# Leaky maxima of x from two ReLUs, right blocks in another order, and a later wait for key copies

## What was changed

Three things are changed. The leaky maximum of x, `p_up`, was one instruction on VectorE for each of four tiles; now ScalarE makes `relu(x)` and `relu(-0.01 x)` and GpSimd subtracts them. In the order of TensorE the narrowest right block (`right(b, 2)`, 128 columns) goes ahead of the other two, and the norms are spread after the first (batch 0) or second (batch 1) tile of the widest one, where before they were spread ahead of its last tile. The wait for the copied keys of batch 1 stands behind the first four matmuls of `first_project`, no longer ahead of them. ScalarE's list is put in a new order to take the new work in.

```diff
--- before.py
+++ after.py
@@ -72,6 +72,9 @@
         p_hi = [sb(f"p_hi{b}", [P, CT, N], F32R) for b in range(B)]
         p_neg_lo = [sb(f"p_neg_lo{b}", [P, CT, N], F32R) for b in range(B)]
         p_mid = [sb(f"p_mid{b}", [P, CT, N], F32R) for b in range(B)]
+
+        x_over = p_slope
+        x_under = [sb(f"x_under{b}", [P, CT, N], F32) for b in range(B)]
 
         main_up = [xyz_sb[b][:, 0:DT // 2, :].rearrange("q t (j c) -> q (t j) c", c=C) for b in range(B)]
         proj = [xyz_sb[b][:, DT // 2:DT, :].rearrange("q t (j c) -> q (t j) c", c=C) for b in range(B)]
@@ -127,6 +130,7 @@
         w_hi_eps_ready = sem("w_hi_eps_ready")
         w_neg_lo_ready = sem("w_neg_lo_ready")
         w_mid_ready = sem("w_mid_ready")
+        x_parts_ready = sems("x_parts_ready", B)
         p_ready = sems("p_ready", B)
         projected = sems("projected", B)
         slope_ready = sems("slope_ready", B)
@@ -148,6 +152,9 @@
 
         block = ctx.enter_context(nc.Block())
 
+
+        RIGHT_ORDER = (2, 0, 1)
+
         def rows(r):
             return slice(r * P, (r + 1) * P)
 
@@ -191,6 +198,13 @@
                 nc.gpsimd.tensor_tensor(p_mid[b][:, t, :], p_hi[b][:, t, :].bitcast(F32),
                                         p_neg_lo[b][:, t, :].bitcast(F32), ALU.add).then_inc(p_mid_ready[b], 1)
 
+            def first_p(b):
+
+                for t in range(CT):
+                    pool.wait_ge(x_parts_ready[b], 2 * (t + 1))
+                    nc.gpsimd.tensor_tensor(p_up[b][:, t, :], x_over[b][:, t, :], x_under[b][:, t, :],
+                                            ALU.subtract).then_inc(p_ready[b], 1)
+
             def add_self(b):
                 for r in range(NT):
                     pool.wait_ge(near_copied[b], r + 1)
@@ -203,6 +217,8 @@
             nc.gpsimd.affine_select(out=ident[:, :], in_=ident[:, :], compare_op=ALU.not_equal, fill=1.0,
                                     base=0, pattern=[[-1, P]], channel_multiplier=1).then_inc(consts_ready, 1)
 
+            first_p(0)
+            first_p(1)
             add_self(0)
             pool.wait_ge(w_hi_ready, W_COUNT)
             pool.wait_ge(w_ninth_ready, W_COUNT)
@@ -250,6 +266,15 @@
                 act.wait_ge(markedT_landed[b][r], 16)
                 nc.scalar.activation(near[b][:, :, rows(r)], markedT[:, b, r, :, :], ACT.Relu,
                                      scale=TAKEN_SCALE, bias=taken_bias[:, 0:1]).then_inc(near_copied[b], 1)
+
+            def first_parts(b, t):
+                act.wait_ge(x_loaded[b], 16)
+                nc.scalar.activation(x_over[b][:, t, :], x_sb[b][:, t, :], ACT.Relu).then_inc(x_parts_ready[b], 1)
+                nc.scalar.activation(x_under[b][:, t, :], x_sb[b][:, t, :], ACT.Relu,
+                                     scale=-SLOPE).then_inc(x_parts_ready[b], 1)
+
+            def high(s):
+                nc.scalar.mul(w_hi[:, s, :, :], w_sb[:, s, :, :], SHRINK / (NEIGHBOURS + 1)).then_inc(w_hi_ready, 1)
 
             def ninth(s):
                 nc.scalar.mul(w_ninth[:, s, :, :], w_sb[:, s, :, :], 1.0 / (NEIGHBOURS + 1)).then_inc(w_ninth_ready, 1)
@@ -292,21 +317,26 @@
                 split_hi(1, 0, s)
 
             copy_norm_row(0)
+            first_parts(0, 0)
+            first_parts(0, 1)
             act.wait_ge(w_loaded, 16 * W_COUNT)
-            for s in range(W_COUNT):
-                ninth(s)
-            for s in range(W_COUNT):
-                nc.scalar.mul(w_hi[:, s, :, :], w_sb[:, s, :, :], SHRINK / (NEIGHBOURS + 1)).then_inc(w_hi_ready, 1)
-            for r in range(1, NT):
-                copy_keyT(0, r)
+            ninth(0)
+            copy_keyT(0, 1)
+            first_parts(1, 0)
+            copy_keyT(0, 2)
+            first_parts(1, 1)
+            copy_keyT(0, 3)
+            high(0)
+            act.wait_ge(consts_ready, 3)
+            make_near(0, 0)
+            high(1)
+            make_near(0, 1)
+            copy_norm_row(1)
+            make_near(0, 2)
+            ninth(1)
             act.wait_ge(w_hi_ready, W_COUNT)
             for s in range(W_COUNT):
                 nc.scalar.mul(w_hi_eps[:, s, :, :], w_hi[:, s, :, :].bitcast(F32), EPS).then_inc(w_hi_eps_ready, 1)
-            act.wait_ge(consts_ready, 3)
-            make_near(0, 0)
-            make_near(0, 1)
-            copy_norm_row(1)
-            make_near(0, 2)
             make_near(0, 3)
             copy_keyT(1, 1)
             seed(1, 0)
@@ -357,15 +387,8 @@
                     key(b, r, rows(r), diag_ps[b][:, rows(r)]).then_inc(diag_keys_made[b], 1)
 
             def right_keys(b, r):
-                dve.wait_ge(right_done[b], r + 1)
+                dve.wait_ge(right_done[b], RIGHT_ORDER.index(r) + 1)
                 key(b, r, slice((r + 1) * P, N), right_ps[b][r]).then_inc(keys_made[b], 1)
-
-            def first_p(b, t):
-
-                dve.wait_ge(x_loaded[b], 16)
-                nc.vector.scalar_tensor_tensor(
-                    out=p_up[b][:, t, :], in0=x_sb[b][:, t, :], scalar=SLOPE, in1=x_sb[b][:, t, :],
-                    op0=ALU.mult, op1=ALU.max).then_inc(p_ready[b], 1)
 
             def nearest(b, r):
                 dve.wait_ge(diag_keys_made[b], r + 1)
@@ -422,16 +445,12 @@
 
             nc.vector.memset(zeros[:, :], 0.0).then_inc(zeros_ready, 1)
             half_norms(0)
-            first_p(0, 0)
-            first_p(0, 1)
             diag_keys(0)
             right_keys(0, 0)
             nearest(0, 0)
             right_keys(0, 1)
             right_keys(0, 2)
             nearest(0, 1)
-            first_p(1, 0)
-            first_p(1, 1)
             nearest(0, 2)
             half_norms(1)
             nearest(0, 3)
@@ -499,13 +518,13 @@
                     mm = nc.tensor.transpose(keyT_ps[b][j][:, rows(r)], keys[b][:, r, rows(j)], ident[:, :])
                 mm.then_inc(keyT_done[b], 1)
 
-            def first_project(b, h):
+            def first_project(b, h, i):
                 pe.wait_ge(p_ready[b], CT)
-                for i in range(HALF):
-                    for t in range(CT):
-                        mm = nc.tensor.matmul(first_proj_ps[b][h][:, i * C:(i + 1) * C], p_up[b][:, t, rows(h * HALF + i)],
-                                              w_ninth[:, 0, t, :], start=(t == 0), stop=(t == CT - 1))
-                mm.then_inc(projected[b], 1)
+                for t in range(CT):
+                    mm = nc.tensor.matmul(first_proj_ps[b][h][:, i * C:(i + 1) * C], p_up[b][:, t, rows(h * HALF + i)],
+                                          w_ninth[:, 0, t, :], start=(t == 0), stop=(t == CT - 1))
+                if i == HALF - 1:
+                    mm.then_inc(projected[b], 1)
 
             def project(b, s, w):
                 def main(h, t, part, weight):
@@ -618,47 +637,52 @@
             for t in range(DT):
                 diag(0, t)
             for t in range(DT):
-                if t == DT - 1:
+                right(0, 2, t)
+            for t in range(DT):
+                if t == 1:
                     pe.wait_ge(consts_ready, 3)
                     spread_norms(0)
                 right(0, 0, t)
             for t in range(DT):
                 right(0, 1, t)
+
             pe.wait_ge(norm_row_copied[0], 1)
-            for t in range(DT):
-                right(0, 2, t)
             transpose_keys(0, 0)
 
             for t in range(DT):
                 diag(1, t)
                 if t in (1, 2):
                     transpose_keys(0, t)
-            for t in range(DT):
-                if t == DT - 1:
+
+            pe.wait_ge(keys_made[0], NT - 1)
+            for t in range(DT):
+                right(1, 2, t)
+            for t in range(DT):
+                if t == 2:
                     spread_norms(1)
                 right(1, 0, t)
-
-            pe.wait_ge(keys_made[0], NT - 1)
             for t in range(DT):
                 right(1, 1, t)
+
             pe.wait_ge(norm_row_copied[1], 1)
-            for t in range(DT):
-                right(1, 2, t)
             transpose_keys(1, 0)
-
-            pe.wait_ge(keyT_copied[1], 1)
 
 
             pe.wait_ge(w_ninth_ready, 1)
             pe.wait_ge(keyT_copied[0], NT - 1)
-            first_project(0, 0)
+            first_project(0, 0, 0)
+
+            pe.wait_ge(keyT_copied[1], 1)
             transpose_keys(1, 1)
             transpose_keys(1, 2)
-            first_project(0, 1)
+            first_project(0, 0, 1)
+            for i in range(HALF):
+                first_project(0, 1, i)
 
             pe.wait_ge(keyT_copied[1], NT - 1)
             for h in range(2):
-                first_project(1, h)
+                for i in range(HALF):
+                    first_project(1, h, i)
             for b in range(B):
                 pe.wait_ge(near_ready[b], NT)
                 pe.wait_ge(lo_ready[b], 2)
```

## The program it belongs to

```
d2 = sq[:, :, None] + sq[:, None, :] - 2.0 * einsum('bdn,bdm->bnm', xyz, xyz)
_, idx = top_k(-d2, 8)
for i in range(NUM_BLOCKS):          # 4, and this twice
    p = where(points >= 0, points, 0.01 * points)
    g = gather(p, idx)
    c = einsum('oi,bin->bon', w_center[i], p)
    gn = einsum('oi,bikn->bokn', w_neighbor[i], g)
    points = (c + gn.sum(axis=2)) / 9 + points
```

## The kernel as it stood

| what | value |
|---|---|
| time, median of 3 | 135.49 us (135.3 to 135.86) |
| the profiled execution's own time | 136.38 us |
| its span in the profile | 134.6 us |
| TensorE busy (PE) | 130.0 us, 97% |
| VectorE busy (DVE) | 94.7 us, 70% |
| ScalarE busy (ACT) | 82.0 us, 61% |
| GpSimd busy (POOL) | 45.6 us, 34% |
| granted TensorE clock | 1.00 |
| chain that ended last | PE 85%, DVE 7%, DMA 4% |

### Its profile

The page is one execution under the profiler, slowest core; times in us unless marked ns, Lnnn a source line. Parts: engine busy times, 40 slices in busy tenths (PEclk is TensorE's granted clock), DMA queues, the critical chain, the costliest instruction groups (busy, mean ns, idle before and its releaser), DMA issues.

```text
span 134.6 us, 2166 instructions
## 1 busy us (share of the span) xinstructions
PE 130.0 (97%) x769; PEld 114.2 (85%) x769; DVE 94.7 (70%) x176; ACT 82.0 (61%) x148; POOL 45.6 (34%) x47
## 2 busy tenths in 40 slices
PE   6999999899999999999999999999999999999992
PEld 1987986788889988998899889889988998899881
DVE  0027999976675987698579857976787778768701
ACT  3005376568658674777568666767676677667740
POOL 2000003496156306530751066025703560364000
DMA  4998041233000000000000000000000000000044
GB/s 131 259 391 310 1 82 39 41 78 78 0 0 5 0 0 2 0 0 0 0 0 0 0 0 0 5 0 0 0 0 0 0 0 0 0 5 0 0 156 156
DMA packets 7318, 5.85 MB, mean 43 GB/s; under 512 B 4624, under 2 KB 5392, under 8 KB 7312
## 3 DMA queue, kind: packets, MB, share of 16 engines
q1 hardware_dynamic: 7312, 5.77, 14.4%
HBM read 3.67 MB, written 1.05 MB: 35 GB/s over the span
## 4 chain that ended last, share of the span: by engine, by line
PE 85%; DVE 7%; DMA 4%; issue 1%; ACT 1%; DVEq 0%; ACTq 0%
PE bank L585 37%; PE bank L513 20%; PE bank L520 10%; PE bank L573 5%; PE bank L506 5%; PE bank L476 4%; DMA xyz_sb<-in_ctx_dram 2%; DVE marked L378 2%; DVE top L376 2%; DMA markedT<-marked 2%; DVE keys L349 2%; PE bank L482 1%; PE bank L596 1%; DVE on_diagonal L343 1%; DVE p_up L366 1%
## 5 line engine op out<-in xcount | busy, mean ns | idle before, releaser
L191 POOL TENSOR_TENSOR p_mid<-p_hi,p_neg_lo 128x512 fp32r<-128x512 f32 x28 | 36.3, 1295 | 52.1 <-DVE p_neg_lo L397 52.1
L585 PE MATMUL bank<-near,proj_hi 128*128 128x512 f32 x108 | 33.4, 390 | 0.0
L585 PE MATMUL bank<-near,proj_lo 128*128 128x512 f32 x108 | 33.3, 389 | 0.0
L397 DVE SCALAR_TENSOR_TENSOR p_neg_lo<-p_hi,p_up 128x512 fp32r<-128x512 f32 x28 | 19.4, 693 | 16.0 <-ACT p_hi L263 15.4
L263 ACT ACTIVATE p_hi<-p_up 128x512 fp32r<-128x512 f32 x28 | 17.7, 633 | 16.9 <-DVE p_up L390 16.9
L585 PEld LDWEIGHTS bank<-near,proj_lo 128*128 128x128 f32 x108 | 20.3, 188 | 4.3
L585 PEld LDWEIGHTS bank<-near,proj_hi 128*128 128x128 f32 x108 | 19.8, 188 | 3.7
L272 ACT CAST proj_hi<-xyz_sb 128x512 fp32r<-128x512 f32 x28 | 17.2, 620 | 8.8 <-DVE xyz_sb L405 8.8
L513 PE MATMUL bank<-w_neg_lo,p_neg_lo 128*128 128x256 f32 x112 | 21.4, 283 | 0.0
L513 PE MATMUL bank<-w_hi,p_hi 128*128 128x256 f32 x112 | 21.4, 283 | 0.0
L390 DVE SCALAR_TENSOR_TENSOR p_up<-bank,p_slope 128x512 f32<-128x512 f32 x28 | 19.2, 687 | 2.5 <-ACT p_slope L259 2.5
(11 more groups left out here) (49 smaller groups left out, 111.5 us busy)
## 6 DMA issues: line engine op xcount, KB each, us to landing
xyz_sb<-in_ctx_dram SPq DMA_DIRECT2D x8, 256.0 KB, 5.7
x_sb<-in_x_dram SPq DMA_DIRECT2D x2, 512.0 KB, 6.1
out_dram<-x_sb SPq DMA_DIRECT2D x3, 256.0 KB, 2.0
w_sb<-in_fside_BxSxS_dram SPq DMA_DIRECT2D x2, 256.0 KB, 6.8
out_dram<-x_sb SPq DMA_DIRECT2D x2, 128.0 KB, 1.7
markedT<-marked SPq DMA_TRANSPOSE x8, 2.5
```

Source lines behind the costliest of these rows:

```text
L191: nc.gpsimd.tensor_tensor(p_mid[b][:, t, :], p_hi[b][:, t, :].bitcast(F32), p_neg_lo[b][:, t, :].bitcast(F32), ALU.add).then_inc(p_mid_rea ...
L397: nc.vector.scalar_tensor_tensor(out=p_neg_lo[b][:, t, :], in0=p_hi[b][:, t, :].bitcast(F32), scalar=UP, in1=p_up[b][:, t, :], op0=ALU.mul ...
L585: mm = nc.tensor.matmul(points[b][o][:, :], part[:, m, rows(o)], near[b][:, m, :], start=False, stop=(h == 1 and part is proj_lo[b] and i ...
```

## Measured

About level: a run takes 0.45% less time than it did.

After the change the kernel took 135.01 us (median of 15 runs, 134.69 to 135.75), against 135.68 us for the kernel before in the same rounds: a ratio of 0.9955, with a 95% interval of 0.9936 to 0.9974. The profiled execution has a span of 133.5 us at a granted clock of 1.00.

What follows compares the result with a forecast made beforehand. The prediction took TensorE to bound the kernel, busy 97% of the span. From 135.49 us it took 0.6 us of removed waits and added 0.05 us given back, for 134.95 us, range 134.5 to 135.6 us.

Steps and rivals of the forecast that it cites:

- What bounds the kernel: Whole kernel: TensorE, busy 97% of the span, sets the time; VectorE's 2.6 us of maxima count only through waits they cause.
- The wait ahead of the projection: TensorE before its first projection: 0.52 us idle for ScalarE's copy of transposed keys, removed by moved wait and VectorE's relief.
- The second spreading of norms: TensorE from 20 to 25 us: 0.08 us idle there should go, since the norms should be ready.
- What is given back: Batch 0's norms, wanted about when four reductions behind the diagonal end: may lose some 0.1 us; 0.05 us in the sum.
- The other side: Before first projection or mix: late key copies or GpSimd maxima cost TensorE about 1 us, giving 136.3 us; slower chance 0.10.
- The eight new passes: Work added to ScalarE: some 4.7 us, expected to fit since it was busy only 2.47 us of 5 before 25 us.
- the four subtractions: Work added to GpSimd: about 1.27 us each, expected to fit since GpSimd had waited for near.
- The rest of the kernel: Later matmuls are unchanged and dense, so the gain of 0.5 to 0.6 us reaches the end.

## Afterwards

### Why the prediction was right in its sum and wrong in two terms of it

The main cause of the outcome: TensorE, which sets the time, lost 1.07 us to waits between its first `right` matmul and its first matmul with `near` (the stretch), and with the change it loses 0.53 us there. The 1.07 us are 0.29 us at the second spreading of norms, 0.68 us ahead of the first projection, and 0.10 us in the projection, whose first eight matmuls took 1.99 us behind that wait and 1.89 us without it. The measure for zero is a kernel that takes the change and puts four more matmuls of the projection ahead of the next key transposes; neither its matmuls nor its weight loads show a wait for another engine in the stretch, and it takes 22.89 us, against 23.96 us before and 23.42 us after. In time it came to 0.9919 of the kernel before (0.9886 to 0.9952), the change as made to 0.9955 (0.9936 to 0.9974).

- **What bounds the kernel.** The prediction said TensorE, with no way for VectorE's 2.6 us of maxima to count beyond the waits that they cause. That held: taking the maxima away alone gained 0.45 us, all of it in waits of TensorE.
- **The wait ahead of the projection.** It was sized at 0.52 us, the idle time in TensorE's row, and 0.68 us went. The prediction said that the change removes it twice over, by the moved wait and by the relief of VectorE. The first is so: with the wait moved alone it went entirely. The second is not: with the maxima moved alone about 0.51 us was left of it, since ScalarE's copy then waited for TensorE's own transposes, 0.20 us, and no longer for the marks.
- **The second spreading of norms.** This is the first mis-sized term: 0.08 us was taken from TensorE's idle time, and 0.28 to 0.29 us went. TensorE had come there ahead of VectorE's reductions. Two parts of the change remove this each by itself: it stayed away with the maxima moved alone, and with the new order of the right blocks alone, which spreads batch 1's norms later.
- **What is given back.** This is the step that failed. The prediction named some 0.1 us for the first spreading of norms and put 0.05 us into its sum. There nothing was lost: that part took 5.65 us before and 5.64 us after. But a new wait of 0.53 us came up that the prediction had not named: TensorE now reaches the next key transposes of batch 1 ahead of VectorE's keys. In the three kernels that have such a stall the transposes start 0.62 us behind the start of these keys. With four more matmuls ahead of those transposes it was gone. About half of it, 0.25 us, comes of the new order of blocks, which spreads batch 1's norms 0.24 us later; with the old order the change gained 0.79 us in the stretch and not 0.54 us.
- **The other side.** A longer list of ScalarE or late maxima from GpSimd, which the prediction named as the way to a slower kernel, did not show: the projection began 0.33 us behind the transposes ahead of it, with no wait for either. The eight new passes added 4.0 us to ScalarE's busy time, where 4.7 us were forecast, and the four subtractions took 1.28 us each, as forecast.
- **The rest of the kernel.** That the gain reaches the end held: behind the stretch the kernel took 101.7 us before and 101.6 us after.

So the forecast of 134.95 us, against 135.01 us measured, came right by luck, of two errors that cancel: the waits removed were worth about 1.07 us and not 0.6 us, and 0.53 us was given back and not 0.05 us. The difference is 0.54 us in the stretch and was 0.55 us in the forecast. The parts do not add up either. The moved wait alone gains 0.50 us, the maxima alone 0.45 us, the order alone 0.21 us, all three 0.54 us: each lets TensorE go ahead only to its next wait, which is VectorE's keys where the wait is moved and ScalarE's copy where it is not. What the wait and the order gain together, without the maxima, was not tried. An estimate from two traces is that they gain as much as the whole change: with the new order of the right blocks alone VectorE starts the keys that TensorE is held by at 16.54 us from the first right matmul (24.40 less 7.86), and with the whole change at 16.54 us too (24.99 less 8.45), because with this order VectorE stands waiting for the norms ahead of its keys, 0.20 us in the one and 0.92 us in the other.

On reading such a trace, the Trainium skill says in "Trainium Kernel Development and Optimization", section "Performance Expectations", that matmul busy time is a bad measure of how near a kernel is to its limit, since matmuls are pipelined, and names the busy share of the weight loads among the good ones. This case agrees as to the matmuls: they were busy 97% of the span before and after, at the second spreading their row idled 0.08 us where 0.29 us were lost, and with the wait moved alone it showed no wait at all at the next transposes, where again 0.29 us were lost. The row of weight loads showed both stalls, but larger than they were, 0.69 and 0.42 us.

### What to carry to other kernels

When a wait is removed from the engine that sets the time, follow that engine to its next wait and ask whether the data there come earlier too; if not, part of the gain moves there, and independent work put ahead of that second wait is what brings it back (0.53 us here, for one line of the kernel put ahead of another). Size a stall by the time between the same two instructions in a version without it, and not by matmul idle time; a gap in the weight loads shows that there is a stall, but not its size. Price the parts of a change one by one: three parts that gain 0.50, 0.45 and 0.21 us gained 0.54 us together, and one of them cost 0.25 us in the company of the others.

### What was not expected of the hardware

The start of the work varies more than the effect that was studied: with the same loads in the same order, TensorE's first `right` matmul began anywhere from 7.86 to 9.04 us in the eight traces, and in the one at 9.04 us a wait of 0.50 us for a load of the coordinates stood ahead of it. A difference of spans between two single profiles holds this too, 0.52 us of the 1.1 us here. Why the start varies is not shown beyond that one wait.

Moving elementwise work from VectorE to GpSimd did not lengthen VectorE's instructions beside it. The subtractions on GpSimd ran at 12.34 to 14.85, 16.01 to 17.29 and 18.12 to 19.39 us, and the searches and marks of VectorE beside them took 0.69 and 0.68 us, as before. The Trainium skill warns in "Perfetto Trace Analysis", section "Optimizing Scalar/DVE Operations", that the two engines share a read port to SBUF, so that moving work between them might not help; in this case the relief was real, 0.45 us of the stretch when it was done alone.
